# A two-layer graph network: the first pass's y1 stores issued by ScalarE instead of by SyncE

## The edit

The function `store` goes from SyncE's program to ScalarE's. ScalarE issues the store of block k-2 right after its eviction of block k-1, and the last two stores at the end. What each store waits for, its data and its semaphore remain.

```diff
                 # SyncE
-                def store(k):
-                    u = k % B
-                    if in_sbuf(u):
-                        return
-                    sp.wait_ge(p1_ev, k + 1)
-                    sp.dma_start(spilled(y1_s, k), ys[SPILT.index(u)][:, :]).then_inc(p1_out[u], 16)
                 for k in range(NB):
                     wait(sp, p1_tp, k - B + 1)
...
                     sp.dma_start(row_home(k).rearrange("p c d -> p (c d)"), node_rows(table, k)).then_inc(rows_in[k % B], 16)
-                    if k >= LAG:
-                        store(k - LAG)
-                for k in range(NB - LAG, NB):
-                    store(k)
                 # ScalarE
+                def store(k):
+                    u = k % B
+                    if not in_sbuf(u):
+                        act.wait_ge(p1_ev, k + 1)
+                        act.dma_start(spilled(y1_s, k), ys[SPILT.index(u)][:, :]).then_inc(p1_out[u], 16)
...
                     act.activation(feats[k % 2], psum[k % 2][:, :], ACT.Copy).then_inc(p1_hT, 1)
                     if k:
                         keep_y(k - 1)
+                    if k > 1:
+                        store(k - 2)
...
+                store(NB - 2)
                 keep_y(NB - 1)
+                store(NB - 1)
```

## The program it belongs to

```python
# x: (100000, 128) f32; 25000 edges, dst sorted and dense at the low rows (100000 * u**2)
h = relu(layernorm(x))
msg = h[src] + relu(edge_attr @ We + be)
h = (1 + epsilon) * h + segment_sum(msg, dst, 100000)
h = relu(batchnorm(h @ W1 + b1))       # y1 = h @ W1: the first pass computes y1 and its statistics
h = relu(batchnorm(h @ W2 + b2))       # second pass: statistics of y2; third pass: the values
x = x + h
x = x + gcn(relu(layernorm(x)), src, dst, W, b)
```

## Where the time went without the edit

| | before |
|---|---|
| median of 3 runs | 1750.48 us |
| the profiled execution's own time | 1752.65 us |
| its span in the trace | 1750.8 us |
| busy TensorE / VectorE / ScalarE / GpSimd | 1320.5 / 1247.0 / 1148.4 / 1209.2 us |
| y1 stores (L946), issued 514.4 to 785.6 us | 66 of 512 KB, median 5.4 us to landing |
| row loads of the first pass (L954) | 98 of 512 KB, median 6.6 us to landing |

### One profiled run, no edit

One profiled execution on the slowest core, in us unless ns is written; L12 is line 12 of the kernel. 1 busy time (PEld: TensorE's weight loads), 2 busy tenths in 40 slices (PEclk: granted clock), 3 DMA queues, 4 the chain that ended last, 5 costly groups with the idle time before them and its releaser, 6 DMA issues.

```text
span 1750.8 us, 24384 instructions
## 1 busy us (share of the span) xinstructions
PE 1320.5 (75%) x5698; PEld 772.5 (44%) x5698; DVE 1247.0 (71%) x4734; ACT 1148.4 (66%) x1968; POOL 1209.2 (69%) x1017
## 2 busy tenths in 40 slices
PE   3566666549989999988999887777776777776770
PEld 1122222115555555553444444334443676676760
DVE  6899999978856454556877554445446999999960
ACT  4799999998976777766777665556555444444430
POOL 7766577843888888677677016756763688888887
PEclk9996555558999999998999999999989889999985
DMA  8899999984589999989665799999998466665653
GB/s 276 300 368 354 346 356 349 318 271 129 99 188 339 346 347 351 333 291 261 206 203 170 302 415 389 404 406 406 404 405 321 85 95 95 91 90 90 98 60 33
DMA packets 196649, 454.69 MB, mean 260 GB/s; under 512 B 44930, under 2 KB 96788, under 8 KB 190280
## 3 DMA queue, kind: packets, MB, share of 16 engines
q1 hardware_dynamic: 118658, 398.50, 61.9%
q0 software_dynamic: 75712, 53.26, 20.7%
q10 hardware_dynamic: 2160, 1.64, 0.4%
HBM read 285.58 MB, written 167.72 MB: 259 GB/s over the span
## 4 chain that ended last, share of the span: by engine, by line
DMA 24%; PE 23%; DVE 18%; issue 5%; ACT 3%; POOL 3%; SPq 1%; ACTq 0%; DVEq 0%; POOLq 0%
PE psum L1243 10%; DMA work<-y_feature_major 9%; DMA rows<-out_dram 7%; DMA out_dram<-big 6%; PE psum L1131 4%; PE psum L1080 3%; POOL out_dram L1388 3%; PE psum L1088 3%; DVE work L1469 2%; DVE m_st L1422 2%; DVE rows L1469 2%; DVE work L1456 2%; DVE rows L1456 2%; DVE work L1418 2%; PE psum L1563 2%
## 5 line engine op out<-in xcount | busy, mean ns | idle before, releaser
L217 POOL DMA_INDIRECT out_dram<-big,places x196 | 306.2, 1562 | 103.4 <-issue 87.9
L1388 POOL DMA_INDIRECT out_dram<-big,places x196 | 312.1, 1592 | 72.0 <-issue 56.7
L1376 POOL DMA_INDIRECT big<-out_dram,dst_i x196 | 201.4, 1027 | 197.0 <-issue 167.1
L1563 PE MATMUL psum<-work,w 128*128 128x512 f32 x392 | 201.0, 637 | 88.2 <-ACT work L1505 88.1
L558 POOL DMA_INDIRECT big<-in_x_dram,src_i x196 | 192.2, 981 | 90.8 <-issue 60.0
L815 POOL DMA_INDIRECT norm<-inv_sqrt_degree,src_i x196 | 185.5, 947 | 70.9 <-issue 70.9
L1397 DVE TENSOR_SCALAR work<-work,cols 128x1024 f32<-128x1024 f32 x98 | 74.8, 763 | 183.9 <-ACT work L1513 183.8
L1131 PE MATMUL psum<-work,w 128*128 128x512 f32 x392 | 184.4, 593 | 0.2 <-ACT work L1184 0.2
L1505 ACT ACTIVATE work<-work,bn_t,bn_s 128x1024 f32<-128x1024 f32 x66 | 81.9, 1241 | 150.6 <-DMA work<-y_feature_major 147.8
L1243 PE MATMUL psum<-work,w 128*128 128x512 f32 x392 | 170.9, 599 | 8.0 <-ACT work L1233 8.0
L690 ACT ACTIVATE big<-big,n_nm,n_rs 128x128 f32<-128x128 f32 x400 | 156.5, 489 | 0.3 <-DVE n_nm L607 0.3
(11 more groups left out here) (204 smaller groups left out, 2891.6 us busy)
## 6 DMA issues: line engine op xcount, KB each, us to landing
work<-y_feature_major SPq DMA_DIRECT2D x132, 512.0 KB, 6.3
rows<-out_dram SPq DMA_DIRECT2D x98, 512.0 KB, 6.6
rows<-in_x_dram SPq DMA_DIRECT2D x98, 512.0 KB, 13.1
out_dram<-big SPq DMA_DIRECT2D x73, 528.0 KB, 13.5
y_feature_major<-work SPq DMA_DIRECT2D x66, 512.0 KB, 5.4
big<-in_x_dram SPq DMA_DIRECT2D x50, 512.0 KB, 7.8
n_x<-in_x_dram SPq DMA_DIRECT2D x48, 512.0 KB, 8.6
out_dram<-big SPq DMA_DIRECT2D x24, 1024.0 KB, 5.7
```

Of the source, the lines that this page charges most:

```text
L217: pool.indirect_dma_start(out=table[:, :], out_offset=bass.IndirectOffsetOnAxis(ap=dest[:, t:t + 1], axis=0), in_=flat(msgs)[:, t * D:(t + ...
L1376: pool.indirect_dma_start(out=edge_rows[:, g * J + j, :], out_offset=None, in_=out[:, :], in_offset=bass.IndirectOffsetOnAxis(ap=dst_i[:, ...
L1388: pool.indirect_dma_start(out=out[:, :], out_offset=bass.IndirectOffsetOnAxis(ap=dest[:, n:n + 1], axis=0), in_=edge_rows[:, n, :], in_off ...
L1563: m = nc.tensor.matmul(psum[u % 2][:, h * BANK:(h + 1) * BANK], w2[:, :], feats[u % 2][:, h * BANK:(h + 1) * BANK], start=True, stop=True)
```

## On the chip

Run time stayed within half a per cent, down by 0.49%.

The changed kernel takes 1743.57 us (median of 8 runs, 1742.05 to 1746.26); the kernel before, in the same rounds, 1750.78 us. The ratio is 0.9951, with a 95% interval of 0.9940 to 0.9962: 7.2 us faster.

What follows compares the result with a forecast made beforehand. First pass bound by TensorE with gaps: 254 us of work in 275, 21 us of late rows. About half was to go, 12 us, less one or two for slower DMA landings: 1740 us, 1730 to 1750 in 8 of 10.

Steps and rivals of the forecast that it cites:

- The main cause, a store's wait in front of the loads: First pass: SyncE sits in a store's wait, so the next load goes out late; removing this may save up to 21 us.
- ScalarE has room for the stores: First pass: 66 issues of about 0.34 us; ScalarE has 0.53 us left per 2.59 us block, enough for two stores in three.
- The feared hold of 1.3 us: Strongest way to slower: each issue holds ScalarE some 1.3 us, three blocks take 8.8 us against 8.4, kernel near 1764 us.
- The second limit: First pass: loads also wait for the scatters of their rows, so only about half of the 21 us goes, about 12 us.
- the window of block 49: First pass: scattered rows that block 49's load must await, estimated to land near 638 us; 49 blocks then end at 772.
- the 7 allowed for: First pass: block 49's load was to bring rows at about 645 us, after its window landed near 638.
- one or two microseconds off: DMA already at a share of 1.12: one or two microseconds taken off the gain for slower landings.
- the sum: End of first pass: from rows at about 645 us, 49 blocks at 2.59 us end it at 772 instead of 784.5.
- The ceiling of 21 us: First pass: 275 us taken against 254 us for 98 blocks; the 21 us between are late rows, the most to win.
- The later passes only shift: Passes after the first: they should only shift in time with the first pass's earlier end.

## Afterwards

### Why the prediction was right, and where it was not

The prediction said 1740 us, 1730 to 1750, faster; measured were 1743.57 us, 7.2 us less than before where some 10 were forecast. Its chance of 0.64 stood on more than 0.5%; the measured 0.49% (interval 0.38 to 0.60%) lies on that bound, just on the side that was given 0.25.

**The main cause, a store's wait in front of the loads: right.** Before, SyncE waited 138.9 us in the pass for the evictions of blocks it was to store, each time with the next loads behind that wait, and not once for a window of scatters. With SyncE's stores one block further behind the loads, nothing else changed and no store on ScalarE, the kernel took 1742.90 us against 1752.06 (ratio 0.9940), the change's gain within the intervals. With most scatters sent to a spare table, so that the loads waited for only 3 of the 14 windows (and the rows lack the other sums), but the stores left on SyncE four blocks behind, it took 1752.59 us against 1752.06: the windows held nothing there. So the 7.2 us come from loads that go out earlier. The wait itself need not go: with the stores one block further back SyncE still waited 138.7 us for evictions, but each load had gone out one block further ahead.

**ScalarE has room for the stores: right.** An issue took 0.34 us, beside a running activation. The feared hold of 1.3 us for each issue didn't come.

**The second limit, and the failed step: the scatters stay where they were.** The prediction took the scatters to end near 703 us and let the window of block 49 land near 638, its rows at 645. The load went out at 640.92 us and the rows were used at 645.48, nearly as said, but by luck, as errors cancelled: GpSimd's signal for that window came at 633.9 us in the kernel before, 4 us ahead of the estimate; the change put it off by 7 us, to 640.9; and the rows then took 4.6 us instead of the 7 allowed for. Where the scatters do keep their pace, with the stores on SyncE six blocks behind, the signal came at 633.3 us, that load went out at 633.38, and TensorE's matmuls never waited over 0.8 us for rows. In the changed kernel the scatters lost 11 us (the last began at 715.02 us instead of 703.80, a scatter landed 9.9 us after its issue instead of 7.4), and SyncE's loads waited 51.3 us for windows, in six waits. This brought two stops of TensorE, 4.4 and 3.8 us, each behind a window that landed 7 us later than before (587.2 and 640.9 us instead of 580.0 and 633.9), and a slowed block behind each (4.09 and 5.18 us instead of 2.59): 12.3 of the 15 us that the pass still takes above 98 blocks of 2.59 us. The prediction saw DMA at a share of 1.12 but took one or two microseconds off for it, from the rows' landing; the price fell on the scatters, and through the windows came back to TensorE. The kernel with the stores six blocks behind on SyncE, where it wasn't paid, took 1740.67 us (ratio to before 0.9927, 0.9910 to 0.9943, against 0.9951, 0.9940 to 0.9962: the intervals just meet).

What slows the scatters is argued, not shown by itself. With loads and stores on two queues (four kernels) a scatter landed 9.5 to 14.5 us after its issue, with both on SyncE's (four kernels) after 7.4 to 7.7, although the kernel with the stores six blocks behind moved more rows and stores in the same time than the changed one. A packet of a scatter took 63 ns before and after, so the time was lost between packets. But on ScalarE a store also goes out 1.5 us later after its eviction, and no run parts that from the queue.

The Trainium skill's page "DMA: Bandwidth & Descriptors", section "Queues, rings and completion order", says that each DMA engine takes the queues that it has work for in turn, a packet at a time. By that rule, as an estimate, a second queue of row traffic leaves the scatters one turn in three instead of one in two. The traces agree in direction, 9.5 to 14.5 us with two queues and 7.4 to 7.7 with one; the turns themselves no trace here shows.

**From 645 us to the end of the pass: the sum was short.** 49 blocks of 2.59 us gave 772 us for the end of the last matmuls; they ended 1.7 us after the eviction of block 96 began (776.42), at 778.1. From block 49's first transposes on there were 49 blocks of transposes but 50 of matmuls, one of 1.72 us left out. After the 3.8 us stop, this block and its matmuls took 5.18 us (from 645.48 to the next transposes at 650.66) instead of 2.59, at a granted clock of 0.60: 2.6 us. A third wait for rows, at 708.76 us, cost 0.9 us. Together 5.2 of the 6.1 us; another 0.5 is that the rows came at 645.48 and not at 645.

**The ceiling of 21 us, all of TensorE's idle time in the pass: reached by no kernel tried.** The best, with the stores six blocks behind on SyncE, took 263.2 us instead of 273.6 from the first transposes to the eviction of block 96. With the stores on ScalarE, most scatters sent to a spare table and only 3 of the 14 windows to wait for, TensorE ran without a gap from 520 to 720 us, but the scatters landed after 14.5 us, ended 52 us later than before the change (the last began at 755.45 us instead of 703.80), and one eviction, whose target holds the last messages, waited 16.2 us for them: 1747.49 us. In each 40 us stretch from 520 to 680 us DMA's share was 1.08 or more, before, after and in that run.

**The later passes only shift: right,** to 2 us: 968.0 us from the eviction of block 96 to the end before, 966.0 after.

### What to carry to other kernels

A load that stands behind a store's wait in an in-order program is late by that wait; before moving the store to another engine, move it further back in the same program (here one number: one block further back gave 9 us, two gave 12). When DMA has no room left (here a share of 1.08 or more), ask which stream a second queue will slow, and what waits for that stream. A wait taken from many short stops and put into a few long ones can also cost clock on TensorE: here 1.5 and 2.6 us behind two stops of 4.4 and 3.8 us.

### What was not expected of the hardware

- Between 520 and 700 us, 62 row loads and 42 stores on two queues left the scatters at 9.9 us to landing; 66 and 44 on one queue left them at 7.7. The scatters' packets took no longer on two queues, 63 ns each, as before the change.
- After the stop of 3.80 us four matmuls took 3.62 us instead of 1.88 and the granted clock was 0.60 over 645.4 to 652.0 us; the stops of at most 0.8 us in the kernel with the stores six blocks behind left it at 1.00 in every 40 us stretch from 520 to 760 us.
